# Max pass of a vision-transformer attention tiled over rows, queries split 69 + 128, q transposed once per part

### What does this kernel compute?

```python
h = concat([cls_tok, patches(x) @ W.T + b], axis=1)        # 128 images, 197 tokens, 256 features
h = h + attention(layernorm(h))                            # 16 heads of 16 features, causal
h = h + feed_forward(layernorm(h))                         # 3 cycles of a 4-layer coupling net, plus a global net

def attention(x, ...):                                     # per head
    q_c = rms_norm(x @ W_DQ.T @ W_UQ.T) * q_norm_w ;  q = [q_c, q_c @ W_QR.T]
    k_c = rms_norm(x @ W_DKV.T @ W_UKV.T [first half]) * k_norm_w ;  k = [k_c, x @ W_KR.T]
    scores = q @ k.T * scale + causal_mask
    out = softmax(scores) @ v @ W_O.T
```

### What was edited?

The transpose of q puts four heads of two parts (high, low) into 128 rows, where two heads of four slots stood, and so needs 8 transposes an image in place of 16. Its result (`qC`) is copied by ScalarE, and eight DMAs spread it into `qZ`, which is kept twice, one for each parity of the image; `kZ` is gone. The max pass takes its stationary rows from `qZ` and uses 48 of each 64 rows. The first group is now 69 queries against 70 keys (16 products of 70 columns, 4 masks of 280), the second 128 queries against 198 keys (16 products of 198 columns, 8 masks of 256). The q transposes stand ahead of the k transposes in a step, and the transposed scores start before the second half of the embedding.

```diff
-            q2 = sb0("q2", [P, 2, H, 4, HD], F32R)
+            q2 = sb0("q2", [P, 2, H, 2, HD], F32R)
...
-            qT = sb0("qT", [P, H // 2, TE], F32R)
+            qC = sb0("qC", [P, H // 4, TE], F32R)
             kT = sb0("kT", [P, 2, H // 2, TE], F32R)
-            qZ = sb0("qZ", [P, 2, H // 2, TE], F32R)
-            kZ = sb0("kZ", [P, 2, H // 2, P], F32R)
+            qZ = sb0("qZ", [P, 2, 2, H // 2, TE], F32R)
...
-        SBANK = (6, 7, 0, 1, 2, 3, 1, 0, 2, 3, 1, 5)
-        MAX_OF = (2, 4, 5, 6, 7)
+        FBANK = ((6, 1), (1, 3))
+        HBANK = ((7, 0), (2, 3), (0, 2), (1, 5))
         W = (6, 7)
-        KB = (3, 4, 1, 5)
+        QB, KB = (3, 5), (4, 1, 3, 5)
...
-            def pad(dst, src, pairs, s):
-                for c in range(2):
-                    rows = slice(c * P // 2, c * P // 2 + P // 2)
-                    sp.dma_start(dst[rows, c, pairs, :].bitcast(F32), src[rows, pairs, :].bitcast(F32)).then_inc(s, 16)
+            def query_rows(par):
+                for v_ in range(2):
+                    for c in range(2):
+                        for at, rows in ((0, 2 * HD), (2 * HD, HD)):
+                            to, of = c * P // 2 + at, v_ * P // 2 + c * 2 * HD
+                            sp.dma_start(qZ[to:to + rows, par, c, v_::2, :].bitcast(F32),
+                                         qC[of:of + rows, :, :].bitcast(F32)).then_inc(q_loaded, 16)
...
-                    for half in range(2):
-                        sp.wait_ge(kT_ready, n * 4 + 2 * half - 2)
-                        pad(kZ, kT[:, par, :, 0:P], slice(4 * half, 4 * half + 4), kZ_loaded[half])
-                    if there(n - 2):
-                        sp.wait_ge(t_done, n * 12 - 12)
-                    else:
-                        sp.wait_ge(qT_ready, n * 4)
-                    pad(qZ, qT, slice(0, H // 2), qZ_loaded)
+                    sp.wait_ge(qC_ready, n * 2)
+                    query_rows(1 - r % 2)
...
-                x_ = qkv[:M, r, t, Q, :, 0:HD].rearrange("p h (o d) -> p h o d", o=1)
-                copy(q2[:M, t, :, 0:3:2, :], x_.to_broadcast([M, H, 2, HD])).then_inc(q_high, 1)
+                copy(q2[:M, t, :, 0, :], qkv[:M, r, t, Q, :, 0:HD]).then_inc(q_high, 1)
...
-            def max_first(m, i, k):
-                dve.wait_ge(s_done, m * 12 + k)
-                v.tensor_reduce(mx[:, 0, 4 * i:4 * i + 4], ps[:, SBANK[3 * i], :].rearrange("p (a b) -> p a b", b=P),
-                                AX.X, ALU.max, negate=True).then_inc(s_max, 1)
-            def max_halves(m, i, k):
+            def max_first(m, half, k):
                 for c in range(2):
                     dve.wait_ge(s_done, m * 12 + k + c)
-                    v.tensor_reduce(mx[:T1, 1, 4 * i + c:4 * i + 4:2],
-                                    ps[:T1, SBANK[3 * i + 1 + c], 0:2 * TE].rearrange("p (a b) -> p a b", b=TE),
+                    v.tensor_reduce(mx[:T1, 0, 8 * half + c:8 * half + 8:2],
+                                    ps[:T1, FBANK[half][c], 0:4 * E1].rearrange("p (a b) -> p a b", b=E1),
+                                    AX.X, ALU.max, negate=True).then_inc(s_max, 1)
+            def max_halves(m, i, k):
+                for c in range(2):
+                    dve.wait_ge(s_done, m * 12 + k + c)
+                    v.tensor_reduce(mx[:, 1, 4 * i + c:4 * i + 4:2],
+                                    ps[:, HBANK[i][c], 0:2 * TE].rearrange("p (a b) -> p a b", b=TE),
...
+            def q_transpose(b):
+                for j2 in range(2):
+                    h = 4 * (2 * b + j2)
+                    for t in range(2):
+                        M = (P, E1)[t]
+                        mm = t_.transpose(ps[:, QB[b], j2 * TE + t * P:j2 * TE + t * P + M].bitcast(F32R),
+                                          q2[:M, t, h:h + 4, :, :].rearrange("p h s d -> p (h s d)"),
+                                          ident_r[:M, :M])
...
+            def rows_of(c):
+                return slice(c * P // 2, c * P // 2 + 3 * HD)
+            def scores_first(m, par, half):
+                for j in range(4):
+                    for c in range(2):
+                        t_.matmul(ps[:T1, FBANK[half][c], j * E1:j * E1 + E1],
+                                  qZ[rows_of(c), par, c, 4 * half + j, 0:T1],
+                                  kT[rows_of(c), par, 4 * half + j, 0:E1], start=j == 0, stop=False)
...
+                for j in (2 * i, 2 * i + 1):
                     for c in range(2):
-                        rows = slice(c * P // 2, c * P // 2 + P // 2)
-                        t_.matmul(ps[:T1, SBANK[3 * i + 1 + c], x_ * TE:x_ * TE + TE], qT[rows, j, P:T],
-                                  kT[rows, par, j, :], start=x_ == 0, stop=False)
+                        t_.matmul(ps[:, HBANK[i][c], j % 2 * TE:j % 2 * TE + TE], qZ[rows_of(c), par, c, j, T1:T],
+                                  kT[rows_of(c), par, j, :], start=j % 2 == 0, stop=False)
+            def mask_first(half):
+                for c in range(2):
+                    t_.matmul(ps[:T1, FBANK[half][c], 0:4 * E1], ident_b[:T1, :T1],
+                              mask0[:T1].rearrange("p a b -> p (a b)"), start=False, stop=True).then_inc(s_done, 1)
+            def mask_halves(i):
+                for c in range(2):
+                    tail = ps[:, HBANK[i][c], 0:2 * TE].rearrange("p (a b) -> p a b", b=TE)[:, :, E1:TE]
+                    t_.matmul(tail, ident_b[:], mask1[:], start=False, stop=True).then_inc(s_done, 1)
...
+                    pe.wait_ge(q2_ready, n * 2)
+                        pe.wait_ge(s_max, n * 12 - 16)
+                    q_transpose(0)
+                    if n == 1:
+                        pe.wait_ge(qkv_ready, n * 4 + 4)
+                    q_transpose(1)
+                    pe.wait_ge(k2_ready, n * 2)
+                    k_transpose(0)
+                    k_transpose(1)
+                    pe.wait_ge(qC_ready, n * 2 - 1)
+                    k_transpose(2)
+                if n > 1 or n == -3 or n == 0:
+                    embed_part(0, 0)
+                if there(m):
+                    pe.wait_ge(qC_ready, n * 2)
+                    k_transpose(3)
+                    if there(n - 3):
+                    if there(m):
+                        pe.wait_ge(kT_ready, n * 4 - 2)
+                if n != 1:
+                    embed_part(0, 2)
+                embed_part(1, 0)
+                embed_part(1, 1)
+                if there(o):
+                    scoresT(o, r % 2, 2)
+                par = 1 - r % 2
+                    pe.wait_ge(q_loaded, n * 128)
+                    if there(m + 4):
+                        pe.wait_ge(hT_ready, m * 2 + 9)
+                    if there(o):
+                        pe.wait_ge(e_done, m * 12 - 4)
+                    scores_first(m, par, 0)
+                    if there(m + 4):
+                        pe.wait_ge(hT_ready, m * 2 + 10)
+                    elif there(m + 3):
+                        pe.wait_ge(h_ready, m * 2 + 8)
+                    scores_halves(m, par, 0)
+                    if there(o):
+                        pe.wait_ge(e_done, m * 12 - 2)
+                    scores_halves(m, par, 1)
+                    mask_first(0)
+                    mask_halves(0)
+                    mask_halves(1)
+                    pe.wait_ge(s_max, n * 12 - 6)
+                    scores_first(m, par, 1)
+                    scores_halves(m, par, 2)
+                    mask_first(1)
+                    mask_halves(2)
+                    pe.wait_ge(s_max, n * 12 - 5)
+                    if there(x):
+                        pe.wait_ge(hnT_ready, x * 2 + 2)
+                    scores_halves(m, par, 3)
+                    mask_halves(3)
+                        pe.wait_ge(s_max, n * 12 - 3)
+                        pe.wait_ge(s_max, n * 12 - 2)
```

More of the change, by code:

```diff
@@ L96, in build @@
         ident_r = sb("ident_r", [P, P], F32R)
-        mask0 = sb("mask0", [P, 4, P], BF16)
-        mask1 = sb("mask1", [P, 2, E1], BF16)
+        mask0 = sb("mask0", [P, 4, E1], BF16)
+        mask1 = sb("mask1", [P, 2, P], BF16)
         rms_eps = sb("rms_eps", [P, 1])
@@ L241, in build @@
         w_tok_loaded = [sem("w_tok_loaded_tiles0_1"), sem("w_tok_loaded_tiles2_5")]
-        s_kz = sem("padded_k_cleared")
+        s_kz = sem("padded_q_cleared")
         s_ff = sem("feed_forward_constants")
@@ L283, in build @@
         qk_transposed = sem("qk_transposed")
-        qT_ready = sem("qT_ready")
+        qC_ready = sem("qC_ready")
         kT_ready = sem("kT_ready")
-        qZ_loaded = sem("q_padded")
-        kZ_loaded = [sem("k_padded_pairs0_3"), sem("k_padded_pairs4_7")]
+        q_loaded = sem("query_rows_loaded")
         s_done = sem("scores_done")
@@ L385, in _ @@
             sp.wait_ge(s_kz, 1)
-            def pad(dst, src, pairs, s):
-                for c in range(2):
-                    rows = slice(c * P // 2, c * P // 2 + P // 2)
```

(136 more changed lines are left out.)

4 lines of the change are left out of this document (removed).

### What does the profiler show before the change?

The page is one execution under the profiler, slowest core; times in us unless marked ns, Lnnn a source line. Parts: engine busy times, 40 slices in busy tenths (PEclk is TensorE's granted clock), DMA queues, the critical chain, the costliest instruction groups (busy, mean ns, idle before and its releaser), DMA issues.

```text
span 489.9 us, 11333 instructions; the slowest of 8 cores (485.4 to 489.9 us)
## 1 busy us (share of the span) xinstructions
PE 440.2 (90%) x4016; PEld 369.1 (75%) x4016; DVE 369.5 (75%) x923; ACT 325.1 (66%) x780; POOL 275.3 (56%) x426
## 2 busy tenths in 40 slices
PE   4988899999999999999999999998699889898750
PEld 4987789889898898898988877877588567575420
DVE  4766966979879779798797997687785587178784
ACT  1165778877877788788777887955645665556340
POOL 9456484775957858759668779563661000350042
PEclk9997999999999999999999897889889999999985
DMA  8434252453434524522323314333000000022003
GB/s 229 141 98 106 67 148 46 119 126 81 118 78 114 130 46 120 129 76 69 78 68 79 70 46 110 70 81 75 3 1 1 1 0 1 0 69 66 0 30 104
DMA packets 26721, 36.67 MB, mean 75 GB/s; under 512 B 2264, under 2 KB 22184, under 8 KB 26664
## 3 DMA queue, kind: packets, MB, share of 16 engines
q1 hardware_dynamic: 26664, 35.93, 29.2%
HBM read 11.13 MB, written 3.23 MB: 29 GB/s over the span
## 4 chain that ended last, share of the span: by engine, by line
PE 48%; DVE 22%; ACT 13%; POOL 7%; issue 6%; DMA 2%; SPq 0%; DVEq 0%; POOLq 0%; ACTq 0%
PE ps L1337 13%; PE ps L1747 8%; DVE mx L1028 6%; PE ps L1432 6%; PE ps L1393 5%; PE ps L1763 4%; ACT p L611 4%; DVE mx L1021 4%; DVE hn L956 4%; POOL qkv L511 2%; POOL p L495 2%; POOL qkv L509 2%; DMA w_tok<-in_w_tok 1%; ACT p L615 1%; ACT a L800 1%
## 5 line engine op out<-in xcount | busy, mean ns | idle before, releaser
L1337 PE MATMUL ps<-xb,w_tok 128*128 128x196 f32 x384 | 85.2, 356 | 2.2 <-DMA xb<-in_x 1.9
L596 POOL TENSOR_SCALAR h<-h,fin 128x256 f32<-128x256 f32 (+1 forms) x28 | 19.5, 710 | 90.4 <-DVE fin L1229 90.4
L1337 PEld LDWEIGHTS ps<-xb,w_tok 128*128 128x128 f32 x384 | 65.5, 200 | 2.8 <-issue 2.1
L1028 DVE TENSOR_REDUCE mx<-ps 69x2 f32<-69x396 f32 x128 | 64.7, 552 | 2.5 <-PE ps L1486 2.4
L611 ACT ACTIVATE p<-ps 128x394 f32<-128x394 f32 x128 | 57.5, 511 | 5.9 <-PE ps L1393 5.0
L495 POOL TENSOR_SCALAR_AFFINE_SELECT p<-p 128x512 f32<-128x512 f32 x64 | 43.7, 682 | 27.4 <-ACT p L611 27.4
L1021 DVE TENSOR_REDUCE mx<-ps 128x4 f32<-128x512 f32 x64 | 42.3, 680 | 22.2 <-PE ps L1479 22.2
L509 POOL TENSOR_TENSOR qkv<-qkv,early 128x256 f32<-128x256 f32 (+1 forms) x32 | 23.1, 722 | 59.1 <-DVE qkv L987 59.1
L1393 PE MATMUL ps<-qZ,kT 128*128 128x396 f32 (+1 forms) x256 | 50.9, 341 | 3.2 <-ACT mxT L604 1.2
L1393 PEld LDWEIGHTS ps<-qZ,kT 128*128 128x128 f32 (+1 forms) x256 | 41.8, 187 | 7.6 <-issue 2.4
L1763 PE MATMUL ps<-a,feed 128*128 128x394 f32 x96 | 37.5, 512 | 5.5 <-ACT a L800 5.5
(11 more groups left out here) (200 smaller groups left out, 1210.8 us busy)
## 6 DMA issues: line engine op xcount, KB each, us to landing
qZ<-qT SPq DMA_DIRECT2D x32, 396.0 KB, 5.1
xb<-in_x SPq DMA_DIRECT2D x16, 588.0 KB, 6.3
kZ<-kT SPq DMA_DIRECT2D x64, 128.0 KB, 2.6
out<-h SPq DMA_DIRECT2D x8, 256.0 KB
out<-h SPq DMA_DIRECT2D x8, 138.0 KB
qZ<-mxT SPq DMA_DIRECT2D x64, 3.1 KB
feed<-in_feed SPq DMA_DIRECT2D x1, 582.5 KB, 11.1
w_tok<-in_w_tok SPq DMA_DIRECT2D x1, 512.0 KB, 7.1
```

The lines of the kernel that those rows point to most:

```text
L1028: v.tensor_reduce(mx[:T1, 1, 4 * i + c:4 * i + 4:2], ps[:T1, SBANK[3 * i + 1 + c], 0:2 * TE].rearrange("p (a b) -> p a b", b=TE), AX.X, AL ...
L1337: mm = t_.matmul(ps[:, W[ft], 0:NP], w_tok[:, k, ft * P:ft * P + P], xb[:, m % XB, k, :], start=k == 0, stop=k == KT - 1)
```

### How long did it take before?

| what | value |
|---|---|
| time, median of 3 runs | 491.93 us (491.58 to 492.23) |
| profiled execution | 491.64 us; span of its slowest core 489.9 us, the other cores 485.4 to 488.8 us |
| busy share of the span | PE 90%, PE weight loads 75%, VectorE 75%, ScalarE 66%, GpSimd 56% |
| busy between 200 and 300 us | PE 97.7 us, VectorE 82.7, ScalarE 81.7, GpSimd 77.1; granted clock 0.95 |
| chain of waits, by engine | PE 48%, VectorE 22%, ScalarE 13%, GpSimd 7% |
| reductions of the first 128 queries | 64 of 128x512 elements, 680 ns each |
| reductions of the last 69 queries | 128 of 69x396 elements, 552 ns each |
| bytes moved | 36.67 MB, mean 75 GB/s |

### What was expected?

The prediction took PE to bound the kernel, busy 97.7 of 100 us. Sixteen images at 1.2 us gave 19 us, less 4 us for ends and waits, leaving 15 us and 477 us, between 465 and 490.

### What happened to the run time?

New time over old: 1.050, so slower.

The change made the kernel slower: 518.07 us against 491.75 us measured beside it, a ratio of 1.050 (1.042 to 1.058). The profiled execution took 519.64 us; the span of its slowest core is 517.9 us, the others 503.6 to 513.3.

A forecast was written before the change was run, and what follows sets the result against it.

The forecast's parts named there:

- TensorE bounds the kernel: Between 200 and 300 us PE was busy 97.7 of 100 us, so its own work must shrink to shorten an image.
- its own work shrinks by 0.95 to 1.45 us an image: PE's net saving per image from fewer q transposes and a cheaper max pass, less the cost of wider masks.
- the four banks of the first 128 queries: Old max pass on PE: two banks took 1.06 us, so the four were put at about 2.1 us.
- the larger masks: Second group of the max pass: mask columns grow from 1120 to 2048, a loss of 0.4 us on PE.
- The products of the second group: Second group of the max pass on PE: its products were taken to stay as they were, with no added cost.
- the q transposes saved: One of two blocks of eight q transposes removed from PE, 0.75 us an image.
- The loop through VectorE follows: VectorE's first reductions shrink from 512 to 280 columns, about 1 us an image, and ScalarE has two copies fewer.
- The spread of q can end late: PE waits for eight DMAs before the max pass; rows 1.5 us late per image give 497 us; slower had chance 0.14.
- The rival's own price: Rows landing 1.5 us late in each image before the max pass: gain gone and 5 us more, 497 us.
- a flat 4 us: Taken off the 19 us gain for the images at both ends and for waits between engines, leaving 15 us.

### Why was the prediction wrong?

The prediction said 477 us and a faster kernel; the measured time is 518.07 us, 5.0% slower. The main cause is that SyncE starts the eight DMAs of an image in series at 0.65 us each, 5.2 us, and TensorE may not begin the max pass before the last has landed. In all sixteen images the pass starts 0.09 us after that landing. The waits for it add up to 30.8 us over the sixteen images, more than the whole loss of 26 us. With these DMAs and their wait left out, so that q is zero, and with one reordering on VectorE (below), the kernel took 482.09 us, a ratio of 0.977.

Point by point:

- TensorE bounds the kernel, and its own work shrinks by 0.95 to 1.45 us an image: right in its sum, at the lower end, but with parts that offset one another. With both new waits removed a steady image takes 18.5 us against 19.55 before, 1.05 us less. From one block's start to the next, the four banks of the first 128 queries had cost 2.4 us an image, where the prediction doubled the first two to 2.1; the first group now costs 1.06 us (estimated 1.0 to 1.5), and the larger masks cost 0.16 us more, not 0.4. The products of the second group, which the prediction kept at their cost, cost 0.14 us more. These terms, with the q transposes saved, would give about 1.8 us; about 0.75 came back in small amounts over the other blocks of the step, which was not isolated.
- The loop through VectorE follows, so that nothing new holds TensorE: wrong as the change was written. VectorE's reductions did get shorter (680 to 438 ns), but those of the second half of the 69 queries' scores came to stand behind two normalisations of 2.25 us, and a later product needs the bank they free. With the issues shared by SyncE and GpSimd, TensorE waited about 1.2 us in each steady image for this, and the kernel took 499.94 us; with the reductions moved ahead as well, 492.98 us. In the changed kernel itself this wait was mostly in the shadow of the first (3.5 us over nine images), and moving the reductions alone gave 522.70 us, no gain.
- The spread of q can end late, and 1.5 us in each image would give 497 us: this is what happened, but the sum that gave 477 us had no term for the spread. That is the step that failed. The prediction compared the time in which one large copy lands (5.1 us) with about 8 us between the first transposes and the max pass, and left out what SyncE needs to start eight DMAs. The rival's own price was too low as well: the rows came 1.9 us late in the mean. The trace of before had the price of an issue, in the instructions of its line 391 (ns an issue, shortest/median/longest; first and last start):

```profile
L391 SPq DMA_DIRECT2D kZ<-kT x64: 590/641/1724, 41.4 to 329.2; - x64
L391 SPq DMA_DIRECT2D qZ<-qT x32: 487/575/598, 44.4 to 331.9; - x32
```

  Eight issues at 0.58 to 0.64 us are 4.6 to 5.1 us, and with a landing of the smaller copies (2.6 us there) they take over 7 us; they start only when both copies of the transposed q are done, and from there TensorE has 6.25 us of other work. The shortfall in the best images is 0.7 us. Halving the number of DMAs at equal bytes gave 501.21 us. A quarter of the bytes at the same number gave 504.11 us: the landing, 1.8 us in place of 2.3, counts in the same sum.
- The loss was larger than the average image tells. In the last four images there are no patches to embed, so TensorE arrives earlier while the issues take as long: the gaps are 3.3, 3.2, 2.6 and 4.1 us there, and these four periods grew from 70.1 to 81.4 us. The prediction took the ends off the gain as a flat 4 us and did not ask what fills TensorE's time there.
- The granted clock was lower, which the prediction left out. Windows of 1 us in the changed kernel; the columns are the window, its length, busy us of PE, its weight loads, VectorE, ScalarE and GpSimd, then the granted clock, the DMA share and GB/s:

```profile
214.00:215.00 1.00, 0.03 (x2) 0.06 (x2) 0.00 (x0) 0.50 (x2) 1.00 (x4) 1.00 0.70 130
215.00:216.00 1.00, 1.00 (x18) 0.89 (x19) 0.00 (x0) 0.00 (x0) 1.00 (x3) 1.00 0.81 306
...
217.00:218.00 1.00, 1.00 (x13) 0.64 (x15) 1.00 (x3) 0.96 (x3) 1.00 (x2) 0.50 0.00 0
218.00:219.00 1.00, 1.00 (x24) 0.66 (x20) 1.00 (x3) 0.24 (x1) 1.00 (x2) 0.50 0.00 0
219.00:220.00 1.00, 1.00 (x28) 0.69 (x24) 1.00 (x4) 0.56 (x2) 1.00 (x2) 0.50 0.00 0
```

  After an idle stretch of 1.36 us (213.61 to 214.97) the clock stood at half, 1.2 of 2.4 GHz, between 217 and 220 us. A pair of value-product blocks then took 0.88 us (218.26 to 219.14), where it took 0.45 us in the kernel before:

```profile
206.00 0.52 PE L1417 MATMUL ps<-p,qkv 128*17 128x197 f32 x8
206.45 0.52 PE L1417 MATMUL ps<-p,qkv 128*17 128x197 f32 x8
```

  A gap alone does not bring this on: behind the longer gaps of 2.23 and 2.14 us, in two earlier images, the clock stayed full (1.00 in every window from 133 to 150 and from 154 to 170 us), and this core has only two such stretches of 3.4 us in the ten steady periods. Most of its half-clock time lies around the first max pass, in the last four periods and behind them. The cores' mean granted clock went from 0.952 to 0.973 down to 0.921 to 0.936, and without the q rows' DMAs it was 0.949 to 0.976, where PE's busy time is 425.2 us and not 436.8. So part of the busy time that the change saved was given back; the lower clock fits this, but its share was not isolated.

The books nearly close. In the ten steady periods the changed kernel took 200.6 us and the one without the DMAs and with the reordering 184.7; of the 15.9 us, 12.1 are gaps and 3.5 the wait for VectorE. In the last four periods it took 81.4 against 68.2 us, and the gaps there are 13.3 against 1.5 us, which leaves 1.4 us. What stays open: the first period is 2.6 us longer than before even without the DMAs (20.8 against 18.2 us); TensorE waits there 1.97 us for VectorE's maxima, as it does with four DMAs (1.98 us, and then runs at half clock), but this was not isolated. Open too is why single issues took up to 2.06 us; each of the six images with a long one has a longer gap.

On sharing issues among engines, the Trainium skill, page "DMA: Bandwidth & Descriptors", section "Issuing engines are not separate DMA queues", says that it saves only the sequencer's own time, "which is usually small relative to the DMA itself". Here one issue took 0.65 us beside a landing of 2.3 us, and eight in series took 5.2 us, more than twice the landing; sharing them between two engines took the kernel from 518.07 to 499.94 us.

### What carries over to other kernels?

When a change replaces few DMAs by many small ones and an engine waits for them all, count issues times the pitch of that queue in the trace, add one landing, and set the sum against the work that the waiting engine has from the first issue to its wait, in the stages at both ends too, where that work is thinner. When work on the bound engine is taken away, go through the in-order queues of the others for what stands in front of the instruction that it will next wait for: here the second wait, 1.2 us an image, was as large as the gain, and showed in full only when the first was gone.

### What did the runs show of the hardware?

- An issue on SyncE took 0.61 us in the median for DMAs of 49.5 and 99.0 KB, 0.59 for a quarter of that and 0.63 for 148.5 KB, with 0.65 us from one to the next in the first case. Single ones took up to 2.06 us, and in five of the eleven images from the second to the twelfth the eight took 5.9 to 6.7 us. The cause of these was not looked for.
- Four of the same DMAs issued from GpSimd took 0.55 us each in the median. With four on each engine a DMA landed in 3.0 us in the median over both, where the eight on SyncE alone took 2.3.
- Row-tiled products of 48 rows, 70 columns and 69 stationary columns, taken alternately from the two halves of the array, cost 0.24 to 0.27 us for eight, 30 to 34 ns each.
- The same tiles with 198 columns and 128 stationary columns cost 0.60 to 0.64 us for eight, where 64 rows, 198 columns and 69 stationary columns cost 0.52 to 0.53.
